# Running the second pair of key tiles half a group late in a fused attention kernel

**Profile.** How to read it: one execution, slowest core, us unless ns; L and a number is a source line. 1 busy time by engine, 2 the same in 40 slices (tenths; PEclk the granted TensorE clock), 3 DMA queues, 4 the chain that set the end, 5 groups by cost and what they waited for, 6 DMA issues and landing times. The chain is left out here.

```text
span 3673.2 us, 71176 instructions
## 1 busy us (share of the span) xinstructions
PE 3600.8 (98%) x26663; PEld 2107.7 (57%) x26663; DVE 3165.5 (86%) x5176; ACT 2539.0 (69%) x4751; POOL 704.3 (19%) x509
## 2 busy tenths in 40 slices
PE   5998999999999999999999999999999999999999
PEld 4997655555555555555555555555555555554898
DVE  7996788888888888888888888888888888883898
ACT  4764277777777777777777777777777777777565
POOL 5991100000000000000000000000000000001697
PEclk9999999999999999999999999999999999999999
DMA  3003512111111111111111111111111111121100
GB/s 136 19 19 139 145 31 42 31 28 33 38 32 27 35 35 34 27 36 36 33 27 35 37 33 27 36 36 33 27 35 36 33 27 36 42 54 30 38 20 22
DMA packets 282101, 148.61 MB, mean 40 GB/s; under 512 B 181792, under 2 KB 233408, under 8 KB 280768
## 3 DMA queue, kind: packets, MB, share of 16 engines
q1 hardware_dynamic: 276976, 140.37, 16.1%
q10 hardware_dynamic: 4816, 4.10, 0.4%
HBM read 106.79 MB, written 32.51 MB: 38 GB/s over the span
## 5 line engine op out<-in xcount | busy, mean ns | idle before, releaser
L1537 DVE TENSOR_REDUCE tops<-coarse 128x1 f32<-128x512 f32 x4016 | 2547.0, 683 | 329.3 <-PE coarse L1360 273.6
L1522 ACT ACTIVATE x_all<-fine 128x512 f32<-128x512 f32 x4096 | 2115.0, 602 | 815.6 <-PE fine L1394 815.6
L1360 PE MATMUL coarse<-key_a,slots 48*128 48x512 f32 x4076 | 1292.1, 446 | 1.7 <-DVE tops L1542 1.2
L1404 PE MATMUL o_ps<-x_all,values 128*17 128x512 f32 x8192 | 1077.7, 598 | 0.6 <-ACT x_all L1522 0.6
L1360 PEld LDWEIGHTS coarse<-key_a,slots 48*128 48x128 f32 x4076 | 531.6, 184 | 909.9 <-DVE tops L1537 693.8
L1394 PE MATMUL fine<-slots,key_b 33*128 33x512 f32 (+1 forms) x3072 | 675.9, 394 | 0.0
L1394 PE MATMUL fine<-slots,key_a 48*128 48x512 f32 x2048 | 573.5, 420 | 0.0
L1394 PE MATMUL fine<-area,key_d 49*128 49x512 f32 x2048 | 563.6, 393 | 0.0
L1394 PE MATMUL fine<-slots,area 64*128 64x512 f32 x2048 | 409.1, 394 | 0.0
L1394 PEld LDWEIGHTS fine<-area,key_d 49*128 49x128 f32 x2048 | 368.3, 186 | 53.5
L1394 PEld LDWEIGHTS fine<-slots,key_b 33*128 33x128 f32 (+1 forms) x3072 | 340.6, 187 | 51.2 <-ACT x_all L1522 2.3
(11 more groups left out here) (232 smaller groups left out, 3177.7 us busy)
## 6 DMA issues: line engine op xcount, KB each, us to landing
slots<-scratch_c_query SPq DMA_DIRECT2D x256, 64.0 KB, 2.0
slots<-scratch_c_query SPq DMA_DIRECT2D x124, 128.0 KB, 2.9
slots<-scratch_q SPq DMA_DIRECT2D x384, 32.0 KB, 1.9
slots<-scratch_q SPq DMA_DIRECT2D x128, 64.0 KB, 1.9
area<-scratch_q SPq DMA_DIRECT2D x128, 64.0 KB, 2.0
slots<-neg_max SPq DMA_DIRECT2D x512, 0.5 KB, 2.0
area<-neg_max SPq DMA_DIRECT2D x512, 0.5 KB, 2.0
x_all<-in_L_attn_X SPq DMA_DIRECT2D x4, 1024.0 KB, 12.4
```

The lines of the kernel that those rows point to most:

```text
L1360: return pe.matmul(bank, queries.coarse[head][t % queries.COARSE[head]][rows, q * P:(q + 1) * P], key_a[t // NQB % 2][rows, kb * 512:(kb + ...
L1404: last = pe.matmul(o_ps[32 * part:32 * part + DK + 1, :], v_all[:, head_of(s, head), kt, :], probs[:, ring(g, HEADS * head + which), r, :] ...
L1522: act.activation(probs[:, ring(g, slot), r, :], fine[slot % 2][:, r, :], ACT.Exp).then_inc(probs_ready, 1)
L1537: dve.tensor_reduce(tops[t % 2][:, head * QT + q, idx % KB:idx % KB + 1], coarse_bank(t, idx), AX.X, ALU.max).then_inc(tops_ready, 1)
```

**Timings so far.**

| | before |
|---|---|
| device time, median of 3 runs | 3677.85 us (3670.58 to 3678.45) |
| device time of the profiled execution | 3675.19 us |
| its span | 3673.2 us |
| PE (TensorE matmul) busy | 3600.8 us, 98% |
| DVE (VectorE) busy | 3165.5 us, 86% |
| ACT (ScalarE) busy | 2539.0 us, 69% |
| POOL (GpSimd) busy | 704.3 us, 19% |
| mean granted TensorE clock | 0.994 |
| L1537, DVE maxima of coarse products | x4016, 2547.0 us busy, mean 683 ns |
| L1522, ACT exponentials | x4096, 2115.0 us busy, mean 602 ns |
| L1404, PE value products | x8192, mean 598 ns |

**Computes.**

```python
# x: (1, 4096, 256); 16 heads of 16 channels; We gives 32 more channels
ctx = X @ We.T
influence = einsum('bqe,bke->bqk', ctx, ctx)
scores = einsum('bhqd,bhkd->bhqk', Q, K) * SCALE + 0.1 * influence[:, None]
attn = softmax(scores, axis=-1)
out = einsum('bhqk,bhkd->bhqd', attn, V)   # then @ Wo.T
```

**Patch.** The group becomes two segments of 7 waves, each with 5 fine and 2 coarse products per half. The first holds slot 0 of this group and slot 3 of the group before, the second slot 2 and slot 1 of this group. Products, exponentials and maxima are the same in kind and number; the waits are counted anew, slot 3 of the last group runs after the last step, and the loads at the head of a step wait for slot 3 of the step before. Lines that are empty are left out.

```diff
--- before.py
+++ after.py
@@ -1062,15 +1062,18 @@
 UNITS = HEADS * QT * KB
 AHEAD = 16
-SEGMENTS = [("CffffffC", "fCfffffC"), ("CfCfff", "CffffC")]
+SEGMENTS = [("CfffffC", "ffffCfC"), ("CfffffC", "fCfCfff")]
+TILES_OF_SEGMENT = [(0, 3), (2, 1)]
 PARTS = [["keys", "cross", "low"], ["old", "new"]]
 def group_of_waves():
+
     segments, ended, products, count = [], [], [0, 0], 0
-    for head, pattern in enumerate(SEGMENTS):
+    for tiles, pattern in zip(TILES_OF_SEGMENT, SEGMENTS):
+        todo = [(slot, at) for slot in tiles for at in range(len(PARTS[slot // HEADS]))]
         waves, chunks = [], [0, 0]
         for k in range(max(len(half) for half in pattern)):
             wave = []
@@ -1080,11 +1083,11 @@
                     products[r] += 1
                     count += 1
                 else:
-                    which, at = divmod(chunks[r], len(PARTS[head]))
-                    wave.append((r, HEADS * head + which, PARTS[head][at], at, None))
+                    slot, at = todo[chunks[r]]
+                    wave.append((r, slot, PARTS[slot // HEADS][at], at, None))
                     chunks[r] += 1
             wave.sort(key=lambda item: item[1] is None or item[3] == 0)
-            ended += [(slot, r) for r, slot, what, at, order in wave if slot is not None and at == len(PARTS[head]) - 1]
+            ended += [(slot, r) for r, slot, what, at, order in wave if slot is not None and at == len(PARTS[slot // HEADS]) - 1]
             waves.append(wave)
         segments.append(waves)
     return segments, ended
@@ -1094,6 +1097,25 @@
 UNITS_IN_GROUP = sum(half.count("C") for pattern in SEGMENTS for half in pattern)
 SLOTS = 2 * HEADS
 TILES_IN_GROUP = 2 * SLOTS
+GROUP_BEFORE = 3
+
+
+def tiles_until(group, slot, r):
+
+
+
+    if group == NG * STEPS:
+        return TILES_IN_GROUP * group - 2 + [half for s, half in TILES_ENDED if s == slot].index(r) + 1
+    e = TILES_ENDED.index((slot, r))
+    missing = 2 if group > 0 else sum(s == GROUP_BEFORE for s, _ in TILES_ENDED[:e + 1])
+    return TILES_IN_GROUP * group + e + 1 - missing
+
+
+def tiles_of_slots(group, slots):
+
+    return max(tiles_until(group, slot, r) for slot, r in TILES_ENDED if slot in slots)
+
+
 INVERT_AFTER = 50
 A_ROWS = DE + DK
 M_ROW = 2 * DK
@@ -1295,7 +1317,8 @@
                 def step(s):
-                    sp.wait_ge(probs_ready, P_LEAD + TILES * s)
+                    if s > 0:
+                        sp.wait_ge(probs_ready, P_LEAD + tiles_of_slots(NG * s, [GROUP_BEFORE]))
                     if s + 1 < STEPS:
                         for head in range(HEADS):
                             queries.load_low(sp, s + 1, head)
@@ -1393,9 +1416,19 @@
                         keys, query = (key_low[0][kp][rows, cols], queries.negated[half][rows, :]) if what == "old" else (key_low[1][kp][rows, cols], queries.low[1][half][rows, :])
                     return pe.matmul(fine[slot % 2][:, r, :], keys, query, start=what == "keys", stop=what in ("low", "new"), skip_group_check=what in PARTS[1])
+                def second_of_before(group, r, what, at):
+
+                    if at == 0:
+                        pe.wait_ge(probs_ready, P_LEAD + tiles_until(group - 1, 1, r))
+                    s, g = divmod(group - 1, NG)
+                    last = score_chunk(s, s % 2, s // NQB % 2, GROUP_BEFORE, 2 * g + 1, r, what, at)
+                    if at == len(PARTS[1]) - 1:
+                        last.then_inc(fine_ready, 1)
+
                 def times_v(s, g, which):
-                    pe.wait_ge(probs_ready, P_LEAD + TILES * s + TILES_IN_GROUP * (g + 1))
+                    group = NG * s + g
+                    pe.wait_ge(probs_ready, P_LEAD + (tiles_of_slots(group, [0, 2]) if which == 0 else tiles_of_slots(group + 1, [GROUP_BEFORE])))
                     if g == 0 and which == 0:
                         pe.wait_ge(sums.ot_ready, s + 1)
                     for r in range(2):
@@ -1448,9 +1481,17 @@
                                             head, q = of_unit(idx)
                                             coarse_product(coarse_bank(t, idx), t, head, q, r, at).then_inc(coarse_ready, 1)
                                         continue
-                                    if at == 0:
-                                        earlier = TILES_ENDED.index(((slot - 2) % SLOTS, r)) + 1 - (TILES_IN_GROUP if slot < 2 else 0)
-                                        pe.wait_ge(probs_ready, P_LEAD + TILES * s + TILES_IN_GROUP * g + earlier)
+                                    group = NG * s + g
+                                    if slot == GROUP_BEFORE:
+                                        if group > 0:
+                                            second_of_before(group, r, what, at)
+                                        continue
+                                    if at == 0 and slot == 0 and group > 0:
+                                        pe.wait_ge(probs_ready, P_LEAD + tiles_until(group - 1, 2, r))
+                                    elif at == 0 and slot == 2:
+                                        pe.wait_ge(probs_ready, P_LEAD + tiles_until(group, 0, r))
+                                    elif at == 0 and slot == 1 and group > 0:
+                                        pe.wait_ge(probs_ready, P_LEAD + tiles_until(group, GROUP_BEFORE, r))
                                     if g == 0 and slot % 2 == 0:
                                         if what == "low":
                                             pe.wait_ge(queries.low_loaded[0][half], queries.LOW_DMAS * count)
@@ -1469,12 +1510,20 @@
                                 times_v(s - 1, NG - 1, which)
                 steps(body)
+                for at, what in enumerate(PARTS[1]):
+                    for r in range(2):
+                        second_of_before(NG * STEPS, r, what, at)
                 for which in range(2):
                     times_v(STEPS - 1, NG - 1, which)
                 keep_running(pe, coarse[0][:, :], key_a[1][half_rows(0, 0, A_ROWS), 0:P], key_a[1][half_rows(0, 0, A_ROWS), 0:512], 10)
             @block.scalar
             def _(act):
+                def exp_of_tile(group, slot, r):
+
+                    act.wait_ge(fine_ready, tiles_until(group, slot, r))
+                    act.activation(probs[:, ring(group - (slot == GROUP_BEFORE), slot), r, :], fine[slot % 2][:, r, :], ACT.Exp).then_inc(probs_ready, 1)
+
                 def take_sums(s):
                     act.wait_ge(pv_done, V_LEAD + 2 * NG * (s + 1))
@@ -1513,19 +1562,22 @@
                 def body(s, half, kp):
                     for g in range(NG):
-                        started = set()
+                        started, group = set(), NG * s + g
                         for e, (slot, r) in enumerate(TILES_ENDED):
                             if slot < 2 and slot not in started:
-                                act.wait_ge(pv_done, 2 * (NG * s + g) + slot + 1)
+                                act.wait_ge(pv_done, 2 * group + slot + 1)
                                 started.add(slot)
-                            act.wait_ge(fine_ready, TILES * s + TILES_IN_GROUP * g + e + 1)
-                            act.activation(probs[:, ring(g, slot), r, :], fine[slot % 2][:, r, :], ACT.Exp).then_inc(probs_ready, 1)
+                            if slot != GROUP_BEFORE or group > 0:
+                                exp_of_tile(group, slot, r)
                             if g == 0 and e == TILES_IN_GROUP - 1 and s > 0:
                                 take_sums(s - 1)
                             if s == STEPS - 1 and g == 1 and e % SLOTS == SLOTS - 1:
                                 high_part(e // SLOTS)
                 steps(body)
+                for slot, r in TILES_ENDED:
+                    if slot == GROUP_BEFORE:
+                        exp_of_tile(NG * STEPS, slot, r)
                 take_sums(STEPS - 1)
             @block.vector
```

**Estimate beforehand.** The prediction took TensorE's order of issue to bound attention. A gain of 56 us, less 8 us for near ties and step work and 1 us for the tail, was summed as 3678 - 48 = 3630 us, range 3610 to 3662.

**Effect.** Faster: a run takes 1.2% less time than it did.

The changed kernel takes 3629.99 us (median of 4 runs, 3627.78 to 3631.11), the kernel before 3675.76 us beside it (3670.58 to 3678.45). The ratio is 0.9879, 95% interval [0.9867, 0.9891]: 46 us, 1.2% less. The profiled execution has a span of 3629.3 us.

The account below looks back on a forecast made before the run.

Parts of the forecast that it names:

- TensorE's order of issue: In attention: said to bound it, 5.74 us a group, 512 groups, about 2940 us; VectorE not the limit by itself.
- near ties: Coarse products in waves 2 and 4 of the second segment come close to VectorE; shares the 8 us given back.
- the work of a step on VectorE: Row maxima and reciprocals of a step disturb VectorE; shares the 8 us given back with the near ties.
- the tail: Slot 3 run after the last step: 1 us given back.
- the gross gain: Two 7-wave segments of 1.83 us make a group 5.63 us, 0.11 us less; 56 us over 512 groups.
- The way to slower: Near ties become waits in two waves of each group, 0.1 us each: group 5.8 us, kernel 3710 us; slower 0.08.
- The expectation for the moved product: First segment's first coarse product one wave later: segment grows 0.15 to 0.23 us, kernel 77 to 118 us.

**Why the prediction was right.**

**What bounded the kernel.** The prediction said that TensorE's order of issue bounds attention, with about 5.74 us a group, and that VectorE does not, although it waits only 0.36 and 0.20 us a group. That held. Taking the same work off VectorE in one place of the kernel before gave 49 us (3627.1 us), in another place nothing (3675.88 us), so it is not VectorE's load that counts but whether one of its results is late.

**The main cause.** The old 6-wave segment held four coarse products with three PSUM banks. The fourth needs the first one's bank, which is free only when that product is computed (0.50 us) and VectorE has reduced it to its row maxima (0.69 us), with 0.03 and 0.05 us to hand it on (medians over the trace): the fourth's weights loaded 1.27 us after the segment's start. In the last of 6 waves they were wanted at 1.04 us. In the last of 7 they load at about the same time, 1.29 us, and are on time. This is shown from both sides. With that one maximum cut from 512 to 128 columns in the kernel before, the weights loaded at 1.04 us and the kernel took 3627.1 us, with no lag and no equal segments; the kernel before took 3676.33 us beside it. In the changed kernel, putting the first coarse product of one segment a wave later makes the fourth late again, and the kernel took 3676.47 us instead of 3629.99. With the coarse products of the second segment in the places of the old 6-wave segment it took 3698.22 us. The lag of the second head's second pair serves to even the segments out to 7 and 7 waves and brings nothing by itself: with every maximum cut to 128 columns the changed kernel took 3622.95 us and the kernel before 3612.33, 11 us less. In that changed kernel the fourth product's weights still load 1.28 us after the start, so in the change they no longer wait for VectorE.

The trace's records of weights that load 0.22 us ahead of their matmul when a bank is free, and within 0.01 us of it when it isn't, agree with what the Trainium skill says (TensorE: Matmul & The Clock Gate, "Step-by-step: what each phase is for"): the engine may pull the load of the next weights ahead under the matmul that runs, while the matmuls themselves stay in program order. In the old 6-wave segment what stood behind the late load, the value phase, began 0.09 us later (1.70 against 1.61 us after the segment's start).

**The size.** The prediction took 0.11 us a group, 56 us, gave back 8 us for near ties and the work of a step on VectorE and 1 us for the tail, and forecast 48 us (the terms add up to 47). Measured were 46 us. Two terms were off in opposite directions, so that the sum came so close is partly luck. In the median over all groups, a group went from 5.746 to 5.652 us: the gross gain was 0.094 us and not 0.11, 48 us and not 56, because a segment takes 1.84 to 1.85 us where 1.83 was forecast. From the first value phase to the last the gain was 45 us, so about 3 us were given back and not 9. The 0.02 us a group that were missing from the gross gain are as much as the 11 us by which the changed layout is the slower one when every maximum is short; that these are the same thing is not shown, and their cause stays open.

**What was given back.** The near ties, coarse products of the second segment whose bank comes free just when it is wanted, are real, but small and in fewer places than feared. In a common group the third product's weights load 0.60 us after the start and its matmul starts at 0.81, and they cost nothing that can be read. Where a step's reciprocal delays VectorE, the third coarse product of the second segment is a wave late and the segment takes 1.94 us instead of 1.84. Placing two coarse products one wave later took the kernel to 3620.54 us, against 3629.67 us beside it; about 6 of these 9 us are that one place in each of 64 steps. The kernel before had such a place too (2.77 instead of 2.69 us, once a step), so it isn't a cost of the change. With all maxima short the changed kernel took 3622.95 us: VectorE holds it up by 7 us in all. That is less than the 9 us of the two moved products, but the ranges of these two kernels overlap (3619.62 to 3624.24 and 3621.38 to 3624.35 us).

**The way to slower** that the prediction named, waits of 0.1 us in two waves of every group, needs coarse products that are late in every group. In the changed layout they are on time. With the second segment's coarse products in the places of the old 6-wave segment two of them are late in every group; that segment took 0.13 us more, and the kernel was slower than before by 0.6%.

**What to carry to other kernels.**

Where n buffers are handed from one engine to another in order, look for the product that needs the first one's buffer again, and add up from the stretch's start: time to compute the first, to reduce it, and to hand it back. If the place of that product comes earlier, the engine stalls there in each round, even if the other engine shows idle time elsewhere. A faster consumer pays only in that one place (49 us here, and nothing in another), and one more wave of room in the order brought nearly the same (46 us) with all the work done. To find it, look for weights that load at the same moment as their matmul instead of ahead of it, in the middle of a stretch (the first products after a value phase do so in every kernel here), and prove it by shortening that one operation and then another of the same size.

**What the runs showed that was not expected.**

A late weight load costs less than its lateness. In the old 6-wave segment it was 0.23 us late, and yet the record of its matmul starts at the same time as with the first maximum short (1.28 and 1.27 us after the segment's start); it only lasts longer, 0.49 instead of 0.39 us, and the segment was 0.09 us longer. The changed kernel with its first coarse product moved has the same picture: weights about 0.24 us late, matmul on time but 0.1 us longer, 0.11 us more from value phase to value phase. When the weights were 0.1 us late, it cost nothing (1.39 instead of 1.29 us, segment 1.84 us). The expectation for the moved product had counted the lateness in full and was too high by a factor of about two.

Lateness beyond the matmul's own start came on top of that, in the one place of a step that shows it. In the kernel before with the 6-wave segment's first maximum short, where a step's reciprocal delays VectorE, the third product's weights and matmul both start 0.66 us after the segment's start; elsewhere that matmul starts at 0.57. From value phase to value phase this takes 2.77 us instead of 2.59, which is 0.09 us for the later start and 0.1 us for the load that no longer runs ahead. In each of these places the sign is the same: weights and matmul start together, and the matmul's record lasts 0.48 to 0.50 us.

The load itself takes 0.18 us and is normally begun 0.22 to 0.23 us ahead. Why it costs only 0.1 us when it isn't ahead was not tried, and the ends of matmuls in the trace are modelled; the later start of the value phase is not.
